# Constants of a state-space decoder layer: loaded by DMA, or made on GpSimd with affine_select

### What is the reference?

```python
def segsum(x):                       # x: decay per step; l = 112 here
    l = x.shape[-1]
    xe = jnp.broadcast_to(x[..., None], x.shape + (l,))
    m1 = jnp.tril(jnp.ones((l, l), dtype=bool), -1)
    s = jnp.cumsum(jnp.where(m1, xe, 0.0), axis=-2)
    m2 = jnp.tril(jnp.ones((l, l), dtype=bool), 0)
    return jnp.where(m2, s, -jnp.inf)
...
h = x * jax.lax.rsqrt(jnp.mean(x * x, axis=-1, keepdims=True) + EPS) * norm_w
proj = jnp.einsum('bsd,od->bso', h, in_proj_w)      # gate, conv channels, dt
hBC = jax.nn.silu(causal_conv(hBC, conv_w, conv_b))
dt = jax.nn.softplus(dt + dt_bias)
A_cs = jnp.cumsum(Ac, axis=-1)
L = jnp.exp(segsum(Ac))
M = jnp.einsum('bcihn,bcjhn->bcijh', Ch, Bh) * jnp.transpose(L, (0, 2, 3, 4, 1))
Y_diag = jnp.einsum('bcijh,bcjhp->bcihp', M, hc)
```

### Which lines change?

GpSimd makes the constants in place: a memset of ones, and then `affine_select`, which keeps an element where an affine function of its partition and column meets a comparison, and otherwise writes a fill value. The identity and the triangle each take one select from a tile of ones, at the start of GpSimd's program; their two loads on ScalarE's queue go. The segment operands take two memsets and five selects, placed after the powers of the input norm, and their two loads on GpSimd's queue go. The copy of `seg_r`'s first block to the three others stays.

```diff
@@ -327,9 +327,11 @@
         def _(pool):
             nc.gpsimd.memset(small[:, 20:21], -0.5).then_inc(pow_set, 1)
             pool.wait_ge(pow_set, 1)
-
+            nc.gpsimd.memset(ones[:], 1.0).then_inc(ones_set, 1)
+            pool.wait_ge(ones_set, 1)
+            nc.gpsimd.affine_select(ident, ones[:], [[-1, P]], ALU.is_equal, 0.0, base=0, channel_multiplier=1).then_inc(ident_in, 16)
+            nc.gpsimd.affine_select(tri, ones[0:S, 0:S], [[1, S]], ALU.is_ge, 0.0, base=0, channel_multiplier=-1).then_inc(tri_in, 16)
             nc.gpsimd.memset(gate_w[:, KD * NE:], 0.0).then_inc(pad_set, 1)
-            nc.gpsimd.memset(ones[:], 1.0).then_inc(ones_set, 1)
 
             def group_scale(g):
 
@@ -348,15 +350,26 @@
             pool.wait_ge(eps_added, 1)
             nc.gpsimd.tensor_tensor(small[:, 2:3], small[:, 5:6], small[:, 20:21], ALU.pow).then_inc(pow_done, 1)
 
-            pool.wait_ge(dt_v, 1)
-            for dst, src in ((seg_r[:, 0:1, :], seg_r0[:, 0:1, :]), (seg_l[:], seg_l0)):
-                pool.dma_start(dst, src).then_inc(segc_in, 16)
+            first_r = seg_r[:, 0, :].rearrange("c (h i) -> c h i", h=HB)
+            nc.gpsimd.memset(first_r, 1.0).then_inc(seg_made, 1)
+            nc.gpsimd.memset(seg_l[:], 1.0).then_inc(seg_made, 1)
+            pool.wait_ge(seg_made, 2)
+            nc.gpsimd.affine_select(first_r, first_r, [[-3, HB], [0, S]], ALU.is_ge, 0.0, base=-3, channel_multiplier=1).then_inc(seg_made, 1)
+            nc.gpsimd.affine_select(seg_l[:], seg_l[:], [[0, BLOCKS], [-1, S]], ALU.is_equal, 0.0, base=-SEGC, channel_multiplier=1)\
+                .then_inc(seg_made, 1)
+            pool.wait_ge(seg_made, 4)
+            nc.gpsimd.affine_select(first_r, first_r, [[3, HB], [0, S]], ALU.is_ge, 0.0, base=5, channel_multiplier=-1).then_inc(seg_made, 1)
+            nc.gpsimd.affine_select(seg_l[:], seg_l[:], [[0, BLOCKS], [0, S]], ALU.is_ge, 1.0, base=-3, channel_multiplier=1)\
+                .then_inc(seg_made, 1)
+            pool.wait_ge(seg_made, 6)
+            nc.gpsimd.affine_select(first_r, first_r, [[0, HB], [1, S]], ALU.is_ge, MASKED, base=SEGC, channel_multiplier=-1)\
+                .then_inc(seg_made, 1)
 
             pool.wait_ge(cs_split, 3)
             pool.dma_start(cs_pos, cs_p[:]).then_inc(cs_out, 16)
             pool.wait_ge(cs_split, 6)
             pool.dma_start(cs_neg, cs_n[:]).then_inc(cs_out, 16)
-            pool.wait_ge(segc_in, 32)
+            pool.wait_ge(seg_made, 7)
             nc.gpsimd.tensor_copy(seg_r[:, 1:BLOCKS, :], seg_r[:, 0:1, :].broadcast_to([SEGK, BLOCKS - 1, HB * S])).then_inc(seg_spread, 1)
             pool.wait_ge(cs_out, 32)
             pool.wait_ge(seg_spread, 1)
@@ -1074,11 +1087,9 @@
                 nc.scalar.copy(stream_t[:, lo:hi, :], turned(x1_banks[n])[:, 0:hi - lo, :]).then_inc(x1_copied, 1)
 
 
-            act.dma_start(ident, const32[:, 0:P]).then_inc(ident_in, 16)
             act.dma_start(norm_row, nw_d[0:1, :].rearrange("o (k p) -> (o k) p", k=KD)).then_inc(norm_in, 16)
             act.dma_start(rows_line, rows_d[0:1].rearrange("o n h -> o (n h)")).then_inc(rows_in, 16)
             act.dma_start(par[:, 0:CPG], par_d[:, 0:CPG]).then_inc(par_first_in, 16)
-            act.dma_start(tri, const32[0:S, P:P + S]).then_inc(tri_in, 16)
             h_high(0)
             h_high(1)
             tap0(0, 0)
```

More of the change, by code:

```diff
@@ L157, in build @@
         w_in = [sem(f"w_in{i}") for i in range(RAW)]
-        x_in, ident_in, norm_in, rows_in, par_in, segc_in, bias_in, scales_in = (
-            sem(n) for n in ("x_in", "ident_in", "norm_in", "rows_in", "par_in", "segc_in", "bias_in", "scales_in"))
+        x_in, ident_in, norm_in, rows_in, par_in, bias_in, scales_in = (
+            sem(n) for n in ("x_in", "ident_in", "norm_in", "rows_in", "par_in", "bias_in", "scales_in"))
         par_first_in, tri_in, gate_in, rows_spread, rows_copied = (
@@ L172, in build @@
             sem(n) for n in ("ones_set", "gate_sum_mm", "gate_sum_done", "mean_diag", "mean_mm", "centred_done"))
-        x_second, norm_turned, norm_copied, seg_spread = (
-            sem(n) for n in ("x_second", "norm_turned", "norm_copied", "seg_spread"))
+        x_second, norm_turned, norm_copied, seg_spread, seg_made = (
+            sem(n) for n in ("x_second", "norm_turned", "norm_copied", "seg_spread", "seg_made"))
         dt_v, dt_a, cs_mm, cs_split, cs_rest = (sem(n) for n in ("dt_v", "dt_a", "cs_mm", "cs_split", "cs_rest"))
```

### What did one profiled run look like?

The page is one execution under the profiler, slowest core; times in us unless marked ns, Lnnn a source line. Parts: engine busy times, 40 slices in busy tenths (PEclk is TensorE's granted clock), DMA queues, the critical chain, the costliest instruction groups (busy, mean ns, idle before and its releaser), DMA issues.

```text
span 399.1 us, 6616 instructions; the slowest of 8 cores (397.0 to 399.1 us)
## 1 busy us (share of the span) xinstructions
PE 383.2 (96%) x2379; PEld 295.7 (74%) x2379; DVE 353.4 (89%) x546; ACT 334.7 (84%) x444; POOL 58.1 (15%) x73
## 2 busy tenths in 40 slices
PE   4888999999999989999999999999999999999996
PEld 4646787678777867778777877787777877777675
DVE  4388889899999989999999999999999999997475
ACT  2348999899999799998799879997899899877741
POOL 2121111110210121111111011011201400115400
PEclk9989999999999999999999999999999999999999
DMA  7999999999999999999999799998999899699401
GB/s 189 298 352 315 337 344 327 335 343 335 336 337 341 337 339 338 340 336 315 305 347 340 280 301 325 346 343 272 313 342 342 296 297 338 250 219 341 158 2 46
DMA packets 18324, 119.69 MB, mean 300 GB/s; under 512 B 2838, under 2 KB 3489, under 8 KB 4215
## 3 DMA queue, kind: packets, MB, share of 16 engines
q1 hardware_dynamic: 16994, 118.05, 89.4%
q0 software_dynamic: 864, 1.07, 1.2%
q10 hardware_dynamic: 434, 0.15, 0.2%
HBM read 118.62 MB, written 0.63 MB: 299 GB/s over the span
## 4 chain that ended last, share of the span: by engine, by line
PE 65%; DMA 16%; ACT 7%; DVE 6%; issue 4%; SPq 1%; DVEq 0%; ACTq 0%
PE proj L434 27%; PE acc L519 17%; DMA raw<-in_w 16%; PE t_pre L542 4%; PE y_ps L622 3%; PE proj L519 2%; ACT w_hi L943 1%; PE acc L896 1%; PE t_pre L415 1%; PE t_mix L597 1%; PE proj L828 1%; PE seg_ps L608 1%; DVE w_lo L1318 1%; PE y_ps L415 1%; DVE w_lo L1316 1%
## 5 line engine op out<-in xcount | busy, mean ns | idle before, releaser
L1318 DVE TENSOR_TENSOR w_lo<-raw,w_hi 128x2048 fp32r<-128x2048 f32 x48 | 108.2, 2285 | 1.6 <-ACT w_hi L945 1.6
L945 ACT CAST w_hi<-raw 128x2048 fp32r<-128x2048 f32 x48 | 91.3, 1912 | 3.5 <-DMA raw<-in_w 3.4
L434 PE MATMUL proj<-w_hi,h_hi 128*112 128x512 f32 x192 | 79.6, 415 | 0.0
L1308 DVE SCALAR_TENSOR_TENSOR w_lo<-raw,gnw,w_hi 128x1024 fp32r<-128x1024 f32 x64 | 79.0, 1290 | 0.2 <-ACT w_hi L936 0.2
L434 PE MATMUL proj<-w_lo,h_hi 128*112 128x512 f32 x192 | 75.6, 394 | 0.0
L434 PE MATMUL proj<-w_hi,h_lo 128*112 128x512 f32 x192 | 75.4, 393 | 0.0
L936 ACT ACTIVATE w_hi<-raw,gnw 128x1024 fp32r<-128x1024 f32 x64 | 70.0, 1148 | 0.8 <-DMA raw<-in_w 0.8
L1403 DVE SCALAR_TENSOR_TENSOR conv<-t_pre,par,conv 128x111 f32<-128x111 f32 (+2 forms) x240 | 59.6, 323 | 6.1 <-ACT conv L983 6.0
L388 POOL TENSOR_TENSOR skip<-hid,rows 112x512 f32<-112x512 f32 x16 | 21.3, 1334 | 191.0 <-ACT hid L997 191.0
L519 PE MATMUL acc<-w_hi,y_hi 128*112 128x512 f32 x112 | 45.7, 408 | 0.0
L519 PE MATMUL acc<-w_lo,y_hi 128*112 128x512 f32 x112 | 44.1, 394 | 0.0
(11 more groups left out here) (243 smaller groups left out, 600.8 us busy)
## 6 DMA issues: line engine op xcount, KB each, us to landing
raw<-in_w SPq DMA_DIRECT2D x108, 1024.0 KB, 16.8
raw<-in_ctx_t SPq DMA_DIRECT2D x1, 1504.0 KB, 16.9
raw<-in_ctx_n SPq DMA_DIRECT2D x1, 1500.0 KB
raw<-in_w SPq DMA_DIRECT2D x1, 512.0 KB, 11.8
decay<-in_x SPq DMA_DIRECT2D x2, 224.0 KB, 3.3
hid<-in_ffn_bias POOLq DMA_DIRECT2D x1, 448.0 KB, 10.5
out_x<-base SPq DMA_DIRECT2D x1, 224.0 KB, 2.4
out_x<-base SPq DMA_DIRECT2D x2, 112.0 KB, 1.8
```

What stands on the lines that cost most here:

```text
L434: mm = pe.matmul(dst, l[:, k, :], w(u)[:, cols(j)], start=first and j == 0 and n == 0, stop=last and j == len(k_tiles) - 1 and n == 2)
L945: nc.scalar.copy(hi_of(u)[:], raw_slot(u)).then_inc(hi_done, 1)
L1308: a = stt(lo_of(u)[:, c], raw_slot(u)[:, c], gnw[:, t:t + 1], hi_of(u)[:, c].bitcast(F32), ALU.mult, ALU.subtract)
L1318: tt(lo_of(u)[:], raw_slot(u), hi_of(u)[:].bitcast(F32), ALU.subtract).then_inc(lo_done, 1)
```

### What were the times without the change?

| | |
|---|---|
| median of 3 runs | 401.8 us (400.58 to 414.87) |
| profiled execution | 400.93 us, span of its slowest core 399.1 us |
| busy share of the span | PE 96%, DVE 89%, ACT 84%, POOL 15% |
| HBM read | 118.62 MB, 299 GB/s over the span |
| chain that ended last | PE 65%, DMA 16%, ACT 7%, DVE 6% |
| GpSimd (POOL) waits for the first step sizes | 10.58 us, to 18.09 us |
| GpSimd's power for the input norm starts | 5.89 us, after 4.73 us without work |

### What did the forecast say?

The prediction took the weights' arrival through full DMA engines to bound the early kernel: 401.8 - 0.95 = 400.85 us at full credit, with nothing for the identity or GpSimd's work, stated as 401.0 us, range 399.0 to 403.3 us.

### Faster or slower?

About level: a run takes 0.32% less time than it did.

Against the kernel before in alternating runs, 21 of each, the changed kernel takes 0.9968 of the time (95% interval 0.9956 to 0.9981), so about 1.3 us less; the medians are 400.61 and 402.19 us. On another chip the same pair, 14 and 23 runs, gave 0.9978 (0.9967 to 0.9988), about 0.9 us less, with medians of 400.00 and 400.67 us. A ratio compares only runs in which no die was slowed by a lower clock, while a median takes in all of them; in the first four experiments, and in the kernel before beside them, every run was slowed (428 to 434 us nearly all), so their times decide nothing, and of their traces only what happens up to the mark near 27 to 29 us is used, where the granted clock from 16 to 28 us was 1.00 on all cores.

The account below looks back on a forecast made before the run.

Parts of the forecast that it names:

- the stretch in which the weights set the pace: 26 to 32 us: DMA engines full (share 1.04, 354 GB/s), TensorE busy 5.08 of 6.00 us, weights arriving too slowly.
- The size: Ahead of the weights: removing four loads, 335 KB at 354 GB/s, gains at most 0.95 us.
- The small discount: From 400.85 us at full credit to 401.0 us, because the weights may not always be the last wait.
- That an earlier start is kept to the end: TensorE is busy for all of 200 to 300 us, so an earlier start is kept and nothing more is added.
- That the earlier identity is worth nothing: At the start: the 4.08 us wait for the identity goes, but work after warming awaits the normalised input; worth nothing.
- That none of GpSimd's work reaches the path: Segment operands, about 3.3 us, fit a hole of over 10 us; identity and triangle, about 0.3 us, precede the norm's power.
- The way to the slower side: Selects at some 10 ns a column delay the first decay several us, TensorE runs dry: 405 us; slower by over 2%: 0.03.

Follow-up runs that it names:

- the first four experiments: Changed kernel with the four loads issued again, issued twice, with warming products held back, with only segment operands on GpSimd: marks 28.10, 29.05, 26.80, 27.05 us; times undecided.

### Why was the prediction right?

**The main cause: four loads, 335 KB, are no longer issued ahead of the weights in the stretch in which the weights set the pace.** The prediction held their traffic to be what can be gained. With the four loads issued again and read by nobody, and everything else as in the changed kernel, the kernel took 1.0002 of the time before (0.9988 to 1.0015); the changed kernel on the same chip took 0.9978 (0.9967 to 0.9988). So the loads are the cause, and not that the constants are there sooner. Whether it is their bytes, as the prediction has it, or also their packets and their issuing, no run parts. Issued twice, the loads moved the start of ScalarE's second pair of casts from the weights, a mark near 27 us, from 28.10 to 29.05 us.

**The size.** The prediction took 335 KB at the 354 GB/s of a stretch with full DMA engines, 0.95 us, for the most that can be gained, and said 0.8 us. (The KB of the rows are of 1024 bytes and the GB of 10^9, so it is 0.97 us.) Measured were 1.3 us on one chip (interval 0.8 to 1.8 us), 0.9 us on another (0.5 to 1.3 us), and 0.96 us by the loads put back, 0.76 us by the medians. The term has the right size. The small discount from it can't be judged, as 0.8 and 0.95 us lie in both intervals, and whether 0.95 us is an upper bound stays open too.

**That an earlier start is kept to the end.** This rested on a TensorE that is busy for all of the stretch from 200 to 300 us. For that stretch it holds: the 17th of ScalarE's 32 exponentials of the decays starts at 222.94 us before and 222.71 us after, the last at 349.89 and 349.67 us (medians of the cores), so a lead of 0.23 us stays 0.22 us. But the prediction said nothing of the time between 32 and 200 us, where TensorE is not full: before the change it is busy for 38.6 to 40.0 us of the stretch from 60 to 100 us, and for 98.7 to 99.9 us of that from 100 to 200 us. There the traces show the lead shrink: before against after it is 0.55 us at the second pair of casts, 0.82 us at the fourth (33.94 and 33.12 us) and 0.23 us at 223 us, and between the kernel with the loads issued again and the changed kernel it goes from 0.93 us at the second pair to 0.18 us at 222 us (four cores). One trace of each scatters by more than that, and the times kept 0.8 to 1.3 us; so this step isn't refuted, but the stretch that it cited doesn't prove it, and that the size came out has luck in it.

**That the earlier identity is worth nothing.** No gain came of it: with the early identity and the loads in place the ratio was 1.0002. But it is not free. The warming products start at 1.65 us instead of some 4.5 us, and then TensorE waits 2.6 us for the normalised input (medians of the cores). What comes next runs slower: the first 32 transposed products take 4.58 us (median of the cores; 4.20 us in a second trace) where they took 3.83 us, and with the warming held back until the input's first half lands they take 3.83 us again. On two of the cores the record of the granted clock falls too. Core 5 of the changed kernel, stretch by stretch:

```profile
core 5: us, PE busy (x) PEld busy (x) DVE busy (x) ACT busy (x) POOL busy (x), PEclk, DMA share, GB/s
...
7.00:10.50 3.50, 2.48 (x14) 1.97 (x14) 3.29 (x6) 1.10 (x2) 3.36 (x6) 0.72 0.95 211
10.50:16.00 5.50, 5.46 (x28) 5.46 (x29) 2.00 (x3) 0.00 (x0) 2.33 (x3) 0.56 0.97 296
```

From 10.5 to 16 us it starts 28 products where the same core started 49 before the change; a granted 0.56 is near the lower level, 1.2 GHz. The Trainium skill (TensorE: Matmul & The Clock Gate, What's actually happening) says that the throttled clock is the default and that activity releases it. The trace of this core agrees: the engine stood idle for 2.16 us before its first product of these stretches, at 6.95 us. On six other cores, with a gap of 2.4 to 2.7 us, the recorded clock stayed at 1.00.

**That none of GpSimd's work reaches the path.** This was wrong in its detail. The seven passes for the segment operands took 5.75 us and not 3.3 us, since the later selects over 448 columns cost 1.0 to 1.4 us and not 0.5 us, and the selects for identity and triangle took 0.57 us and not 0.3 us. The waiting time had room for both: the first two were over 4 us before the power of the norm, and the seven ended at 13.56 us, 13.9 us ahead of the copy that uses them. But VectorE is slower beside them: the second half of the normalisation, which TensorE waits for, took 1.21 us where it had taken 0.54 us. VectorE on core 3 before the change and on core 1 of the changed kernel (the two halves, ns least/median/most, first and last start):

```profile
L1337 DVE TENSOR_SCALAR y<-decay,small x2: 542/544/546, 6.5 to 6.9; 112x512 f32<-112x512 f32 x2
```

```profile
L1348 DVE TENSOR_SCALAR y<-decay,small x2: 548/881/1214, 6.8 to 7.2; 112x512 f32<-112x512 f32 x2
```

The long one ends at 8.44 us, across GpSimd's first memset of the segment operands at 7.68 us. The same length, 1.21 us, shows on every core and in each variant with these passes; no run leaves out the passes alone. TensorE feels it: its transposes of the second half start 1.12 or 1.13 us behind those of the first on every core, where it was 0.57 to 0.80 us before. Core 5 of the changed kernel:

```profile
6.95 0.61 PE L428 MATMUL t_pre<-const,y 112*128 112x112 f32 x4 [2.16 <-DVE y L1348]
8.07 0.61 PE L428 MATMUL t_mix<-const,y 112*128 112x112 f32 x4 [0.52 <-DVE y L1348]
```

The Trainium skill (SBUF — State Buffer, SBUF: two separate sides) states that VectorE and GpSimd share a pair of ports under an exclusive lock: of a VectorE instruction in a two-port mode and an instruction of GpSimd, the one that starts first holds the pair for its whole length and the other blocks. The trace shows the overlap and the longer time, and neither the mode nor the lock. It also shows a case against: before the change GpSimd's power (0.79 us from 6.72 us on core 3) lay beside the same instruction, which took 0.54 us.

**Whether this costs anything at the end.** The next projection starts at 15.1 us instead of 14.1 us (medians), behind the slow half and the slow products. The weights that come next are late in either kernel, and nothing shows that this microsecond costs anything at the end: with the warming held back, the projection started at 14.65 us and the second pair of casts at 26.80 us, as in the changed kernel. What the kernel would take with the warming held back stays open.

**The way to the slower side.** It needed selects of some 10 ns a column. They cost 2.3 ns a column for the identity (0.29 us over 128 columns) and 1.3 to 3.1 ns for the segment operands.

### What carries over to other kernels?

Where the weights' stream sets the pace, even small loads that share the DMA engines cost about their bytes at the full rate, 335 KB for 0.8 to 1.3 us here, and making a constant on an idle engine gave about that. Check it by issuing the load into unused memory: that separates the load itself from when the data is there, which no reading of the waits does. Follow a lead through the kernel before calling it kept: one full stretch late in the kernel says nothing of the stretches ahead of it. Start warming products so late that the first real products follow on them, and it is worth trying to keep GpSimd's passes away from the one VectorE instruction on which TensorE waits.

### What did the runs show that was not expected?

- A select on GpSimd over 127x448 bf16 took 0.59 us at first and 0.96, 1.02 and 1.37 us a few microseconds later, with nothing in its form changed but the conditions; a 128x128 f32 select took 0.29 us.
- A VectorE instruction of 0.54 us took 1.21 us beside GpSimd's new work, with a spread of only 5 ns between the cores.
- With the identity there some 2.9 us sooner (medians), TensorE's first 32 transposed products were slower, 4.58 us in one trace and 4.20 us in another against 3.83 us, behind the gap that opened after the warming; with the warming held back they took 3.83 us again.
- The core whose recorded clock was low for longest at the start (0.72 from 7 to 10.5 us, 0.56 from 10.5 to 16 us) and whose projection started last, at 16.48 us, had the shortest span of the eight, 396.2 us.
